# Audio tower on one core: two shared-expert groups ahead of the routed tiles instead of three, and layer one in one piece

### Which function is being tuned?

```python
# x (32, 375, 80): 93 windows of 8 frames (stride 4) for each of 32 batch entries, 640 values each
h = relu(win @ W1 + b1); h = relu(h @ W2 + b2)        # 640 -> 256 -> 256
h = (h - mean) * rsqrt(var + eps) * gamma + beta      # batch norm over all 2976 rows
h = h + attention(layernorm(h))                       # 16 heads of 64
z = layernorm(h)
shared = gelu(z @ sh_up[0]) @ sh_down[0]              # 256 -> 1024 -> 256, every row
p, idx = top_k(softmax(z @ router_w), 2)              # 8 experts, 2 for each row
routed = sum over k of p[k] * (gelu(z @ rt_up[idx[k]]) @ rt_down[idx[k]])
out = shared + routed + z + h
```

### What was edited?

Layer one reads its moving operand as one run of 382 columns, gaps between the batch entries included, where it read four pieces of 94; what follows it keeps 372 columns. In the drain of attention the first two shared tiles of the up projection move in between the last heads' work, and ScalarE takes one turned tile earlier in the last group. `G1`, the number of shared groups ahead of the routed tiles, is 2 instead of 3. The first shared group's down projection starts with four of its eight slices, and the orders of VectorE and ScalarE around it are others. The combinations are spread over six groups instead of five, and the last chunk's addition no longer waits for its combination: the combination waits for the addition.

```diff
             TK = FG
-            N1 = GB * TK
+            PAD = TK + 2
+            N1 = (GB - 1) * PAD + TK
             raw_s = sb(c, "raw_s", [P, 7, HD])
...
             frames = sb(c, "frames", [FG, 2, GB, XW])
-            grp = [sb(c, "grp%d" % i, [P, 2, 3, GB, TK + 2], F32R) for i in range(2)]
-            t1 = sb(c, "t1", [P, MC, N1])
-            t1s = sb(c, "t1s", [P, 2, MC, N1], F32R)
+            grp = [sb(c, "grp%d" % i, [P, 2, 3, GB, PAD], F32R) for i in range(2)]
+            t1 = sb(c, "t1", [P, MC, N])
+            t1s = sb(c, "t1s", [P, 2, MC, N], F32R)
             stats = sb(c, "stats", [P, MC, NG, 6])
...
                             ins = pe.matmul(l1_ps[:, m, 0:N1], w1[:, wp, tap, m * P:(m + 1) * P],
-                                            grp[g % 2][:, dp, q, :, s:s + TK], start=(k == 0), stop=(k == 14))
+                                            grp[g % 2][:, dp, q, :, :].rearrange("p b t -> p (b t)")[:, s:s + N1],
+                                            start=(k == 0), stop=(k == 14))
                             k += 1
...
                             for wp, dp in PASSES:
-                                ins = pe.matmul(l2_ps[:, m, 0:N1], w2[:, wp, q, m * P:(m + 1) * P], t1s[:, dp, q, :],
+                                ins = pe.matmul(l2_ps[:, m, 0:N], w2[:, wp, q, m * P:(m + 1) * P], t1s[:, dp, q, :],
                                                 start=(k == 0), stop=(k == 5))
...
                 for _ in range(22):
-                    pe.matmul(l1_ps[:, 0, 0:N1], w2[:, HI, 0, 0:P], t1s[:, HI, 0, :], start=True, stop=True)
+                    pe.matmul(l1_ps[:, 0, 0:N], w2[:, HI, 0, 0:P], t1s[:, HI, 0, :], start=True, stop=True)
...
                     turn(g, NU - 3)
+                    pe.wait_ge(sx_in, 16)
+                    pe.wait_ge(sh_lo, SH_PARTS)
+                    pe.wait_ge(shifted, NG * NU - 1)
+                    shared_up(pe, sc_ps[:, 0, 0:N], 0)
                     output(g, NJ - 3)
...
                     turn(g, NU - 1)
+                    pe.wait_ge(shifted, NG * NU)
+                    shared_up(pe, sc_ps[:, 1, 0:N], 1)
                     output(g, NJ - 2)
...
                     output(g, NJ - 1)
-                    pe.wait_ge(sx_in, 16)
-                    pe.wait_ge(sh_lo, SH_PARTS)
-                    pe.wait_ge(shifted, NG * NU)
-                    for f in range(2):
-                        shared_up(pe, sc_ps[:, f, 0:N], f)
...
                             take_k(g, p + 1, g)
+                        if p == NJ - 1 and not ahead:
+                            take_turned(g, 2 * p - 2)
                         exps(g, 2 * p + 1)
...
                             take_v(g, "v" + V[2 * p])
-                        if p >= 1:
+                        if p >= 1 and (p < NJ - 1 or ahead):
                             take_turned(g, 2 * p - 2)
-                        elif behind:
+                        elif p == 0 and behind:
                             take_turned(g - 1, NU - 2)
...
         with ExitStack() as c:
-            G1 = 3
+            G1 = 2
             YR = 8
...
             gathered = [sem(c, "gathered_%d" % b) for b in range(YR)]
+            last_first = sem(c, "last_first")
             first = sem(c, "first")
...
                             in_offset=bass.IndirectOffsetOnAxis(ap=y_at[:, k, b:b + 1], axis=0)
-                            ).then_inc(gathered[b % YR], 16)
+                            ).then_inc(last_first if (b, k) == (NC - 1, 0) else gathered[b % YR], 16)
...
                 store_split(sp, LN)
-                for g in range(2, G1 + 1):
+                for g in range(2, G1):
                     sp.wait_ge(up_done, g * FC)
...
                 def down(w, g, cs=range(C)):
-                    if cs[0] == 0:
-                        pe.wait_ge(act_rest, 1)
                     for c in cs:
+                        down_part(w, g, c, range(FC))
+
+                def down_part(w, g, c, fs):
+
+                    if fs[0] == 0:
+                        if c == 0:
+                            pe.wait_ge(act_rest, 1)
                         if c == 2:
...
                             ge(pe, summed, (g - 1) * C + (3, 2)[c])
-                        k = 0
-                        for f in range(FC):
-                            if c == 0:
-                                pe.wait_ge(act_lo, g * FC + (f + 1))
-                            for dp, wp in PASSES:
-                                at = 2048 + f * HD
-                                ins = pe.matmul(dn_chunk(c), act_s[:, dp, f, c * P:(c + 1) * P], w[:, wp, at:at + HD],
-                                                start=(k == 0), stop=(k == 3 * FC - 1))
-                                k += 1
+                    for f in fs:
+                        if c == 0:
+                            pe.wait_ge(act_lo, g * FC + (f + 1))
+                        for k, (dp, wp) in enumerate(PASSES):
+                            at = 2048 + f * HD
+                            ins = pe.matmul(dn_chunk(c), act_s[:, dp, f, c * P:(c + 1) * P], w[:, wp, at:at + HD],
+                                            start=(f == 0 and k == 0), stop=(f == FC - 1 and k == 2))
+                    if fs[-1] == FC - 1:
                         ins.then_inc(dn_done, 1)
...
                 up(wS, 0, range(2, FC))
+                down_part(wS, 0, 0, range(0, 4))
                 back_tile(pe, LG, 1, 1, LN, z_rows)
                 back_tile(pe, LG, 1, 0, LN, z_rows)
-                down(wS, 0, range(0, 1))
+                down_part(wS, 0, 0, range(4, FC))
+                down_part(wS, 0, 1, range(0, 4))
                 logits_tile(pe, LG, LN)
-                down(wS, 0, range(1, C))
+                down_part(wS, 0, 1, range(4, FC))
+                down(wS, 0, range(2, C))
                 rank_tile(pe, LG, LN)
                 up(wS, 1)
-                down(wS, 1)
-                up(wS, 2)
-                down(wS, 2, range(0, 2))
+                down(wS, 1, range(0, 2))
                 pe.wait_ge(taken[0], number(LG, "rank"))
...
                 turn_rows(0)
-                down(wS, 2, range(2, C))
+                down(wS, 1, range(2, C))
                 pe.wait_ge(x_lo, 1)
...
-                gelus(0, range(0, 7))
+                gelus(0)
                 hi(act, LG, 1, 1, LN)
                 hi(act, LG, 1, 0, LN)
-                gelus(0, range(7, FC))
                 exp_logits(act, LN)
-                gelus(1)
+                act.activation(warm[:, :], zero_c[:, :], ACT.Gelu).then_inc(warmed, 1)
                 act.wait_ge(w0_in, 32)
...
                 w0_part(1)
-                gelus(2, range(0, 4))
+                gelus(1)
                 w0_part(2)
-                gelus(2, range(4, FC))
                 w0_part(3)
+                load_split(act, G1)
                 take_x(0)
...
                     dve.wait_ge(dn_done, g * C + (c + 1))
-                    if g == LN:
+                    if g == LN and c < C - 1:
                         dve.wait_ge(combined, LN * C + c + 1)
...
                     acc = h_chunk(b // C, b % C)
-                    dve.wait_ge(gathered[b % YR], b // YR * 32 + 32)
-                    dve.wait_ge(*((summed, b + 1) if b < LN * C else (kept, NG)))
+                    last = b == NC - 1
+                    dve.wait_ge(*((last_first, 16) if last else (gathered[b % YR], b // YR * 32 + 32)))
+                    dve.wait_ge(*((summed, b + 1) if b < LN * C or last else (kept, NG)))
                     for k, done in ((0, first), (1, combined)):
+                        if k == 1 and last:
+                            dve.wait_ge(gathered[b % YR], b // YR * 32 + 16)
                         dve.scalar_tensor_tensor(out=acc, in0=y_ring(b, k), scalar=p_q[:, k, b:b + 1], in1=acc,
...
                     for e in range(1, E):
+                        if e % 2 == 0:
+                            split(1, e // 2)
                         ch.then(dve.tensor_tensor(tiles_f[:, 2, e:e + 1], tiles_f[:, 2, e - 1:e], found[:, e - 1:e], ALU.add))
...
                 splits(0, range(1, 2))
-                fused_root(dve, 1, LN)
-                splits(0, range(2, 4))
+                fused_root(dve, 1, LN, range(0, 6))
+                splits(0, range(2, 3))
+                fused_root(dve, 1, LN, range(6, 9))
+                splits(0, range(3, 4))
                 normalise(dve, LG, 1, LN, z_rows)
-                splits(0, range(4, 7))
+                splits(0, range(4, FC))
                 lo(dve, LG, 1, 1, LN)
                 lo(dve, LG, 1, 0, LN)
-                splits(0, range(7, FC))
                 handed(dve, LG)
+                add(0, 0)
                 take_logits(dve, LG, LN)
...
                 route(dve, LN, "shift")
-                add(0, 0)
                 for step in ("sum", "recip", "scale", "top", "index", "expert", "masks", "both"):
                     route(dve, LN, step)
```

(39 more changed lines are left out.)

### What does the profiler show before the change?

One profiled execution on the slowest core, in us unless ns is written; L12 is line 12 of the kernel. 1 busy time (PEld: TensorE's weight loads), 2 busy tenths in 40 slices (PEclk: granted clock), 3 DMA queues, 4 the chain that ended last, 5 costly groups with the idle time before them and its releaser, 6 DMA issues. The chain is left out here.

```text
span 1036.9 us, 24359 instructions
## 1 busy us (share of the span) xinstructions
PE 1010.7 (97%) x8436; PEld 944.6 (91%) x8437; DVE 643.2 (62%) x1608; ACT 506.1 (49%) x1127; POOL 423.9 (41%) x541
## 2 busy tenths in 40 slices
PE   7998999999999999999999899999999999999997
PEld 7996898888889888888988899999999999999997
DVE  4666767878788787878867665243433344254565
ACT  3553454454545455454545455354554455345442
POOL 1001653254352625435252333315671555202885
PEclk9999999999999999999999999999999999999999
DMA  9735999921000101000011525314332414112564
GB/s 177 137 63 185 363 346 344 345 67 38 16 15 29 30 29 25 34 15 15 30 31 61 170 61 168 116 61 142 128 107 79 142 61 138 34 61 68 146 173 118
DMA packets 104085, 113.22 MB, mean 109 GB/s; under 512 B 29825, under 2 KB 94817, under 8 KB 104033
## 3 DMA queue, kind: packets, MB, share of 16 engines
q1 hardware_dynamic: 75532, 73.72, 23.3%
q0 software_dynamic: 17632, 27.02, 9.1%
q10 hardware_dynamic: 10868, 11.80, 3.5%
HBM read 49.43 MB, written 62.95 MB: 108 GB/s over the span
## 5 line engine op out<-in xcount | busy, mean ns | idle before, releaser
L1389 POOL TENSOR_TENSOR prob<-prob,rc 93x372 f32<-93x372 f32 x128 | 108.0, 846 | 237.9 <-DVE rc L1268 235.9
L976 PE MATMUL pj_ps<-xg,wA 128*128 128x372 f32 x768 | 164.2, 348 | 0.9 <-DVE xg L802 0.3
L1949 DVE TENSOR_TENSOR act_s<-sc_ps,act_s 128x384 fp32r<-128x384 f32 (+1 forms) x84 | 41.4, 494 | 161.8 <-ACT sc_ps L1797 160.5
L976 PEld LDWEIGHTS pj_ps<-xg,wA 128*128 128x128 f32 x768 | 125.3, 188 | 9.0 <-DVE xg L802 3.2
L1795 ACT ACTIVATE act_s<-sc_ps 128x384 fp32r<-128x384 f32 (+1 forms) x84 | 36.9, 439 | 148.6 <-PE sc_ps L1692 145.4
L962 PE MATMUL pj_ps<-wB,xg 128*93 128x512 f32 x384 | 102.0, 401 | 0.0
L1586 POOL DMA_INDIRECT raw<-y_rows,y_at x48 | 63.3, 1319 | 78.9 <-issue 78.9
L1706 PE MATMUL dn_ps<-wA,act_s 128*128 128x256 f32 x720 | 85.8, 279 | 0.0
L1706 PEld LDWEIGHTS dn_ps<-wA,act_s 128*128 128x128 f32 x720 | 83.7, 188 | 0.0
L1023 PE MATMUL y_ps<-wB,oT 128*128 128x256 f32 x576 | 78.1, 280 | 1.7 <-DVE oT L1272 1.7
L1132 ACT ACTIVATE qT<-pj_ps 128x372 f32<-128x372 f32 x64 | 30.8, 481 | 96.9 <-PE pj_ps L976 95.2
(11 more groups left out here) (225 smaller groups left out, 2113.1 us busy)
## 6 DMA issues: line engine op xcount, KB each, us to landing
slots<-zeros SPq DMA_DIRECT2D x8, 3072.0 KB, 23.3
y_rows<-zeros SPq DMA_DIRECT2D x5, 2688.0 KB, 20.9
rows_in<-slots SPq DMA_DIRECT2D x22, 384.0 KB, 3.5
y_rows<-rows_out ACTq DMA_DIRECT2D x22, 384.0 KB, 2.5
raw<-in_L_ffn_routed_up POOLq DMA_DIRECT2D x7, 1024.0 KB, 5.4
raw<-in_L_ffn_routed_down POOLq DMA_DIRECT2D x7, 1024.0 KB, 8.0
ln_out<-split SPq DMA_DIRECT2D x8, 744.0 KB, 3.2
frames<-in_x SPq DMA_DIRECT2D x8, 400.0 KB
```

Source lines behind the costliest of these rows:

```text
L976: ins = pe.matmul(pj_ps[:, t, 0:N], wA[:, wp, at:at + P], xg[:, dp, m, :], start=(k == 0), stop=(k == 5))
L1389: pool.tensor_tensor(p, p, rc[:, u % 2, :].unsqueeze(2).broadcast_to([TP, 4, SL]), ALU.mult).then_inc(scaled, 1)
```

### What were the times without the change?

| | before |
|---|---|
| time, median of 3 (lowest to highest) | 1038.14 us (1036.07 to 1038.95) |
| profiled execution, its time and its span | 1038.55 us, 1036.9 us |
| TensorE busy | 1010.7 us (97%) |
| VectorE, ScalarE, GpSimd busy | 643.2, 506.1, 423.9 us |
| waits of TensorE in the drain (568 to 577 us) | 0.65, 0.38, 0.66, 0.64 us |
| waits of TensorE in shared groups 0 to 2 (580 to 636 us) | 0.32, 1.14, 0.79, 1.22, 0.67 us |
| last matmul ends / span ends | 1031.0 / 1036.9 us |

### What happened to the run time?

The kernel now needs 0.89% more time.

The changed kernel takes 1047.31 us (median of 6 runs, 1045.53 to 1048.22) against 1038.10 us (6 runs, 1036.07 to 1038.95): a ratio of 1.0089, 95% interval 1.0076 to 1.0102. The prediction was 1034.2 us and its range ended at 1038.0. The profiled execution of the changed kernel has a span of 1045.8 us, that of before 1036.9: 8.9 us more.

A forecast was written before the change was run, and what follows sets the result against it. TensorE was taken to bound the kernel nearly everywhere, busy 97% of the span. The terms -2.0 (layer one), -2.0 (drain), -0.5 (second group), +2.5 (rows) and -1.9 (end) gave -3.9 us: 1034.2 us, range 1029.5 to 1038.0.

The forecast's parts named there:

- the time at which the rows arrive: Before the first routed tile: TensorE asks near 611 us, scatter, landing and load allow about 614.5, so 2.5 us more wait.
- strongest rival: First tile's rows come 8 to 10 us after TensorE wants them, giving 1042 us; no chance of its own given.
- all slower cases: Whole kernel: outcomes slower by over 0.3%, chance 0.11.
- the wait of 1.22 us before: TensorE's wait for the first tile's rows, arriving at 631.80 before the change; the forecast counted 2.5 us more.
- a wait of 0.79 us: TensorE's wait in the second shared group, expected to go partly: 0.5 us saved.
- Layer one: the term of 2.0 us: Layer one's matmuls: one piece saves 7.5 ns each over 240, given as 1.8 us, entered in the sum as -2.0.
- Drain and first group: TensorE's waits in attention's drain and first shared group: shared tiles between and an earlier down projection save about 2 us.
- The end: After the last matmul: gathers finish early, leaving some 4 us in place of 5.9, so 1.9 us saved.

### Why was the prediction wrong?

**The cause.** Taking one shared group away from ahead of the routed tiles took away the work that had hidden the way of the last group's rows to the first routed tile: ranks, six scatters one behind the other, their landing, SyncE's register reads, and the load of the first tile's rows. That way was not made shorter. TensorE ran dry at 616.5 us and waited 9.48 us for rows that came at 625.9, where it had waited 1.22 us. So of the 16.64 us of matmuls that left this stage only 4.6 us were saved, while 15.8 us came on behind the tiles. With the third group put back, its orders with it, and the rest of the change kept, the kernel took 1034.5 us, a ratio of 0.9982 to the kernel before; with the group moved but the last group's six scatters left out it took 1035.4 us, a ratio of 0.9988. The changed kernel's ratio is 1.0089.

**The step that failed: the time at which the rows arrive.** The prediction's sum had this term as 2.5 us more wait. It put TensorE's request near 611 us and the arrival at about 614.5, which leaves 5.2 us from the start of the last scatter (609.31) for its landing and the load together. The changed kernel needs 15.9 us for that: 6.96 until the last scatter has landed, 2.9 of register reads on SyncE, 6.03 for the load. Even without the traffic of other copies it is 11.0 us (4.60, 2.8 and 3.58, with two copies of other data held back until the rows were there), so the links were mis-sized by 5.8 us, and the traffic added 4.9. The register reads had not been counted at all. All three prices stand in the trace of before. SyncE read registers for 2.8 us (625.34 to 628.11), the load took 3.56 us, and the last gather, an indirect DMA of the same kind, let VectorE start at 1033.0, 4.7 us after its own start:

```profile
1028.29 1.29 POOL L1586 DMA_INDIRECT raw<-y_rows,y_at  x1 [0.30 <-issue]
```

Nor was TensorE's way to the ranks, 1.24 us shorter than before, of use, as VectorE gave the slots at 600.7 us in place of 600.2. TensorE itself asked at 616.5 and not near 611; had it been earlier, it would have waited longer.

The prediction named a wait of 8 to 10 us, for the reason that routing itself is not earlier, as its strongest rival, at 1042 us, and gave all slower cases together 0.11. That wait is what happened. Its price was too low as well: the gains counted against it ahead of the rows were either not there (layer one) or were themselves waited off, and slower matmuls followed the wait.

**What the wait of 1.22 us before had meant.** The prediction gave it no cause and added 2.5 us to it. The chain of the kernel before shows where it came from (SPq is SyncE's sequencer, in time order):

```profile
622.89 2.06 PE up_ps L1651 x12
624.96 0.33 SPq L901
625.58 0.48 SPq L1512
...
628.11 3.56 DMA rows_in<-slots
631.80 0.84 PE pj_ps L1680 x6
```

Line 901 is the load of the next shared group's input. SyncE stood at it for 17.4 us, until the up projection of group 2 was over, and issued the load of rows only behind it, at 628.11 us, 18.8 us after the last scatter had started. So the 1.22 us came from SyncE's order, and said nothing of how long the way over the scatters is. In the changed kernel ScalarE issues that input load and SyncE stands at the scatters instead. With three groups ahead and the rest of the change kept, the load of rows was issued at 616.66 and the wait was gone, which is part of the 0.2% gained there.

**Part of it is traffic that the move brought together.** The load of the next shared group's input (issued 1.4 us after the start of the last scatter) and the fetch of expert 1's weights (issued 3.6 us ahead of the load of rows) fell into this path. With both held until the rows were there the landing took 4.60 us, the load 3.58, the wait 4.59, and the kernel 1042.1 us, a ratio of 1.0058: about 3 us by the ratios. These are the windows of the changed kernel (from:to and length; busy time of TensorE, of its weight loads, of VectorE, ScalarE and GpSimd; then the granted clock, the DMA share and GB/s):

```profile
618.00:620.00 2.00, 0.00 (x0) 0.00 (x0) 0.00 (x0) 0.00 (x0) 0.00 (x0) 1.00 0.77 262
620.00:623.00 3.00, 0.00 (x0) 0.00 (x0) 0.00 (x0) 0.00 (x0) 0.00 (x0) 0.54 1.02 395
623.00:626.00 3.00, 0.01 (x1) 0.04 (x1) 0.00 (x0) 0.00 (x0) 1.02 (x1) 0.50 0.77 250
626.00:629.00 3.00, 3.00 (x14) 3.00 (x15) 0.62 (x1) 0.81 (x1) 2.92 (x2) 0.50 0.09 10
```

All DMA engines are busy from 620 to 623 us, at 395 GB/s, so the small load of 384 KB has to share them with the 2 MB of weights. The Trainium skill, "DMA: Bandwidth & Descriptors", section "Where 436 GB/s comes from", gives 435 GB/s as the ceiling of the 16 ports, and says that between HBM and SBUF a lower limit of about 358 GB/s for each core binds. The 395 GB/s here lie under the ceiling of the ports, so the trace agrees with that; they lie above the lower limit, so there the measurement decides.

**A wait also costs behind itself.** TensorE was idle from 616.5 us; the granted clock was 1.00 from 618 to 620, 0.54 from 620 to 623 and 0.50, that is 1.2 GHz, from 623 to 629, and the last chunk's 24 matmuls take 4.56 us where the kernel before takes 3.07 at full clock. The stretch from the transposes to the first tile is 5.56 us long in place of 4.35. With 50 spare matmuls in the wait the same steps (six transposes, then 24 matmuls) took 0.82 and 3.08 us, at a granted clock of 1.00, though the DMA engines were as busy then (share 1.03 from 618 to 620 us, 1.01 from 620 to 623); so the idle time made them slow and not the traffic. That it is worth anything in the kernel's time was not shown (ratio 1.0087, interval 1.0070 to 1.0104). The Trainium skill, "TensorE: Matmul & The Clock Gate", section "What's actually happening", says that "the default state is throttled, and activity releases the throttle"; the trace agrees, with 0.50 behind the idle time and 1.00 again from 631 us, when the matmuls had gone on for 5 us.

**The other waits in the second shared group were not on the path.** The prediction counted 0.5 us for a wait of 0.79 us there. That wait went, but the changed kernel waits 0.49 and 2.29 us for slices of act_s while VectorE counts the tiles, and its matmuls there are slower (granted clock 0.82 from 604 to 608 us, 1.00 before). With VectorE's slices put ahead of the count the 2.29 us went, the wait for the rows became 13.35 us, and the time was 1047.2 us (ratio 1.0101), not faster.

**Layer one: the term of 2.0 us was not there.** The prediction took the 10 ns by which its matmul was longer than layer two's for the cost of four pieces, and 2.5 ns for six more columns. At 376 columns in one piece the matmul took 343 ns, at 382 in one piece 351, at 376 in four pieces 350: pieces cost 7 ns and the six columns 8, so nothing is left (by TensorE's timeline its stage ends 0.15 us sooner). The step was wrong in its method too: it multiplied a difference of durations by 240, while the matmuls overlap. Thirty in a row take 5.63, 5.64 and 5.47 us in the three forms, so on the path the pieces and the columns each cost between 5 and 6 ns, and one piece alone, without the extra columns, would have saved about 1.3 us (an estimate, 240 times that).

**Drain and first group: right in kind, and some half of the size.** The waits of 0.65, 0.38 and 0.66 us in the drain and the one of 1.14 us behind it are gone. But at the joint behind the drain, where two shared tiles had stood, TensorE now idles 1.38 us in place of 0.32, and the first shared matmuls in the changed kernel's profile took 3.82 us in place of 2.28 (a granted clock of 0.83 from 577 to 587 us, 1.00 before). TensorE reached the ranks 1.24 us earlier, where 2 us were forecast. With two groups ahead even this is waited off.

**The end: right.** From the last matmul to the end of the span 5.86 us became 3.92, a gain of 1.94 us where 1.9 was forecast. The gathers end in time, and the last combination waits for the last addition.

### What carries over to other kernels?

Before independent work is moved away from a joint, ask what it hides: follow the dependent way across the joint (here ranks, scatters, landing, register reads, load) from its first to its last link, give each link its duration, and compare the arrival with the moment when the engine would run dry after the move. A small wait at the joint does not say how long that way is: look at what held the load back (here it was the issuing engine's own queue, for another copy). The links must be priced with the traffic that will then run beside them.

### What was not expected of the hardware?

- A scatter of 124 rows issued by GpSimd counts as landed 4.4 to 4.6 us after its start in two runs (one with no other load issued, one with the load of 744 KB issued 2.5 us after it), and 6.96 us with that load issued 1.4 us after it; six in a row are issued in 9.6 us.
- The same load of 384 KB took 3.58 us with no other issued beside it, 3.70 us when issued 0.09 us ahead of a fetch of 2 MB, 5.29 us when issued 0.17 us ahead of the load of 744 KB, and 6.03 and 7.76 us when issued 3.6 and 1.8 us behind the start of the fetch of 2 MB. So what runs beside a small load can double it, and being issued first did not always protect it.
- Between the landing that lets SyncE go on and the next DMA it issued lay 2.9 us of register reads (616.95 to 619.82), 2.8 us in the kernel before, in which the trace shows nothing else on the path.
- Six more columns in layer one's matmul, 376 to 382, cost 8 ns of its duration and between 5 and 6 ns on the path, where the prediction had counted 2.5 ns. Why was not found out.
